# Cross-attention groups: another order of key selection, second score unit and value sums

## What was changed

It reorders the cross groups alone. TensorE gets a step of its own for them (`short_step`): keys of group n+2 are selected in the second quarter instead of the first; the second score unit is in the fourth quarter instead of the third, ahead of the turning of the maxima, and the first maxima unit of group n+2 comes behind that turning; the value sums of a group are done in the first quarter of the next group instead of in its own fourth, and those of the last group within the first expert. ScalarE takes the keys and makes the second exponential in the same new places. VectorE makes Qf ahead of the first maxima of n+2 instead of behind them.

```diff
-EXP_CHUNK = {"alibi": (2, 1, 2, 1), "cross": (0, 1, 1, 0), "late": (2, 2, 2, 2)}
+EXP_CHUNK = {"alibi": (2, 1, 2, 1), "cross": (0, 1, 0, 1), "late": (2, 2, 2, 2)}
...
@@ ScalarE, step(n)
+                crossing = group_of(n)[0] == "cross"
                 for j in range(4):
+                    if j == 1 and n + 2 < end and crossing:
+                        take_k(n + 2)
                     exps(n, j)
                     if j == 0 and n not in (0, LATE):
                         take_sums(n - 1)
-                    if j == 0 and n + 2 < end and group_of(n + 2)[0] != "alibi":
+                    if j == 0 and n + 2 < end and group_of(n + 2)[0] != "alibi" and not crossing:
                         take_k(n + 2)
...
@@ VectorE, step(n)
-                if n + 2 < end:
+                crossing = group_of(n)[0] == "cross"
+                if n + 2 < end and not crossing:
                     maxima(n + 2, 0, last=2)
                 if n + 1 < end:
                     finish_q(n + 1)
+                if n + 2 < end and crossing:
+                    maxima(n + 2, 0, last=2)
...
@@ TensorE
+            def short_step(n):
+                end = chain_end(n)
+                for j in range(4):
+                    if j == 1 and n + 2 < end:
+                        if n + 1 < end:
+                            maxima(n + 1, 2)
+                        select_k(n + 2)
+                    elif j < 3 and n + 1 < end:
+                        maxima(n + 1, j + 1)
+                    scores(n, j)
+                    if j == 0:
+                        of = n - 1
+                        for s in stages_of(group_of(of)[0], 3):
+                            sum_values(of, s)
+                    if j == 1:
+                        turn_sums(n - 1)
+                    if j == 3 and n + 1 < end:
+                        turn_maxima(n + 1, min(n + 3, end))
+                    if j == 3 and n + 2 < end:
+                        maxima(n + 2, 0)
+                    for use in batch_work(n, j):
+                        bring(use)
+                if n + 3 < end:
+                    pe.wait_ge(sm["qfin_done"], n + 2)
+                    select_q(n + 3)
...
             def step(n):
+                if group_of(n)[0] == "cross":
+                    short_step(n)
+                    return
...
@@ TensorE, moe(), first expert of the first row
+                            for s in stages_of("cross", 3):
+                                sum_values(LATE - 1, s)
+                        up(b, 2 * e + 1)
+                        if (b, e) == (0, 0):
                             turn_sums(LATE - 1)
-                        up(b, 2 * e + 1)
```

## The program it belongs to

```python
def _L0_xattn_ref(query, key, value, mask, wq, bq, wk, bk, wv, bv, wo, bo):
    B, S, D, H = (2, 256, 128, 16)
    DK = D // H
    ...
    q = _proj(query, wq, bq)
    k = _proj(key, wk, bk)
    v = _proj(value, wv, bv)
    scores = jnp.einsum('bhqd,bhkd->bhqk', q, k) / jnp.sqrt(jnp.float32(DK))
    scores = jnp.where(mask[:, None, :, :] == 0, -jnp.inf, scores)
    p_attn = jax.nn.softmax(scores, axis=-1)
    x = jnp.einsum('bhqk,bhkd->bhqd', p_attn, v)
    x = x.transpose(0, 2, 1, 3).reshape(query.shape[0], -1, H * DK)
    return jnp.einsum('bsd,ed->bse', x, wo) + bo
...
x = x + _L0_attn_ref(_layernorm(x, axis=-1), ...)
x = x + _L0_xattn_ref(_layernorm(x, axis=-1), ctx_1024, ctx_1024, mask_BxSxS2_ik0, ...)
x = x + _L0_ffn_ref(_layernorm(x, axis=-1), ...)
```

## Where the time went without the edit

| what | value |
|---|---|
| median of 3 runs | 1015.69 us (1014.3 to 1021.5) |
| profiled execution | 1014.74 us, span 1012.9 us |
| TensorE (PE) busy | 846.1 us, 84% of the span |
| VectorE (DVE) busy | 688.3 us, 68% |
| ScalarE (ACT) busy | 551.3 us, 54% |
| GpSimd (POOL) busy | 370.9 us, 37% |
| chain that ended last | PE 62%, DVE 19%, ACT 8%, POOL 5%, issue 4% |

### One profiled run, no edit

How to read it: one execution, slowest core, us unless ns; L and a number is a source line. 1 busy time by engine, 2 the same in 40 slices (tenths; PEclk the granted TensorE clock), 3 DMA queues, 4 the chain that set the end, 5 groups by cost and what they waited for, 6 DMA issues and landing times.

```text
span 1012.9 us, 17800 instructions
## 1 busy us (share of the span) xinstructions
PE 846.1 (84%) x7042; PEld 435.4 (43%) x7045; DVE 688.3 (68%) x1544; ACT 551.3 (54%) x798; POOL 370.9 (37%) x399
## 2 busy tenths in 40 slices
PE   2699999998878887999987799989899869797645
PEld 1255555555544445556655234333333323343324
DVE  4777777775555548788897777677777724545687
ACT  3255655555555544544553465647566557567444
POOL 2334334441333543200010556555656540220344
PEclk9799999999999989999999799999999988898857
DMA  8000000001000000000000000000000000000001
GB/s 281 21 1 2 1 1 2 2 1 48 1 1 2 1 1 2 1 1 2 1 1 1 1 2 1 1 1 2 1 1 2 2 1 1 0 0 0 1 1 42
DMA packets 3903, 10.94 MB, mean 11 GB/s; under 512 B 1110, under 2 KB 1622, under 8 KB 3491
## 3 DMA queue, kind: packets, MB, share of 16 engines
q1 hardware_dynamic: 3824, 9.83, 3.0%
HBM read 8.78 MB, written 1.05 MB: 10 GB/s over the span
## 4 chain that ended last, share of the span: by engine, by line
PE 62%; DVE 19%; ACT 8%; POOL 5%; issue 4%; DMA 1%; SPq 0%; POOLq 0%; ACTq 0%; DVEq 0%
PE sum_bank L1556 13%; PE ring_bank L1474 10%; PE pair_bank L1339 9%; PE pair_bank L1507 6%; DVE Mneg L1043 6%; PE ring_bank L1339 5%; PE sum_bank L1339 4%; PE sel_bank L1339 4%; ACT probs L688 2%; POOL ex L488 2%; DVE stats L910 2%; PE ring_bank L1565 2%; POOL probs L555 1%; PE pair_bank L1683 1%; PE pair_bank L1686 1%
## 5 line engine op out<-in xcount | busy, mean ns | idle before, releaser
L1043 DVE TENSOR_REDUCE Mneg<-ring_bank 128x1 f16<-128x512 f32 (+3 forms) x576 | 312.5, 576 | 105.3 <-PE ring_bank L1474 60.0
L688 ACT ACTIVATE probs<-pair_bank 128x1024 f32<-128x1024 f32 (+2 forms) x256 | 240.5, 970 | 128.5 <-PE pair_bank L1507 52.9
L503 POOL TENSOR_TENSOR probs<-Kf,c 128x2048 f16<-128x2048 f16 (+1 forms) x32 | 68.8, 2151 | 190.4 <-DVE Kf L1034 119.1
L547 POOL TENSOR_TENSOR diag<-probs,seen 128x256 f32<-128x256 f32 x128 | 92.7, 728 | 95.3 <-ACT probs L688 94.2
L1474 PE MATMUL ring_bank<-stage,Qr 128*128 128x512 f16 x256 | 96.0, 396 | 29.2 <-DVE Mneg L1043 21.7
L1474 PE MATMUL ring_bank<-probs,Qr 128*128 128x77 f16 (+4 forms) x512 | 98.8, 255 | 21.9 <-DVE Mneg L1043 13.2
L1556 PE MATMUL sum_bank<-probs,Vone 128*9 128x128 f32 (+4 forms) x1024 | 91.2, 439 | 8.4 <-ACT probs L688 6.7
L480 POOL TENSOR_TENSOR rstd<-rstd,half 128x4 f32<-128x4 f32 x24 | 24.3, 1012 | 167.3 <-DVE rstd L922 167.0
L1507 PE MATMUL pair_bank<-Qf,stage 128*128 128x512 f16 x256 | 76.5, 383 | 0.5 <-ACT probs L688 0.5
L743 ACT ACTIVATE probs<-pair_bank 128x512 f32<-128x512 f32 x72 | 42.7, 594 | 62.5 <-PE pair_bank L1339 62.4
L1507 PE MATMUL pair_bank<-Qf,probs 128*128 128x512 f16 (+4 forms) x320 | 74.7, 321 | 0.5 <-ACT probs L688 0.5
(11 more groups left out here) (272 smaller groups left out, 1696.4 us busy)
## 6 DMA issues: line engine op xcount, KB each, us to landing
stage<-w_split_dram SPq DMA_DIRECT2D x1, 2304.0 KB, 15.2
w<-w_down_dram SPq DMA_DIRECT2D x1, 1152.0 KB, 5.2
x<-x_in_dram SPq DMA_DIRECT2D x4, 256.0 KB, 3.5
out_dram<-x SPq DMA_DIRECT2D x4, 256.0 KB, 2.1
c<-k_dram SPq DMA_DIRECT2D x1, 641.0 KB, 6.7
diag<-pen_in_dram SPq DMA_DIRECT2D x1, 616.0 KB
w<-penT_in_dram SPq DMA_DIRECT2D x1, 616.0 KB
we<-w_slots_dram SPq DMA_DIRECT2D x1, 576.0 KB, 16.1
```

The costliest lines, as they stand in the source:

```text
L503: nc.gpsimd.tensor_tensor(alone_of(n)[:, :, 0:kw], Kf[:, n % 2, 0:kw].unsqueeze(1).to_broadcast([P, GH, kw]), c16[:, K_HEAD:K_HEAD + GH].u ...
L547: nc.gpsimd.tensor_tensor(diag[:, u], probs[:, u].rearrange("p (r c) -> p r c", r=2)[:, :, k * P:(k + 1) * P], seen[:].unsqueeze(1).to_bro ...
L688: nc.scalar.activation(probs[:parts, (i * units + u) % slots].rearrange("p (a b) -> p a b", a=2)[:, :, 0:width], pair[:, :, 0:width], ACT. ...
L1043: last_part = nc.vector.tensor_reduce(Mneg[:, i % 2, t:t + tiles, 32 * g + M_ROW], bank[:, c:c + tiles * w].rearrange("p (t k) -> p t k", ...
```

## Expected

No engine is full in the cross groups; TensorE's waits on round trips through other engines in fixed order bound them. Removing 12.5 us, less 4 and 2 coming back, saves 6.5 us: 1009 us, between 1003.5 and 1014.5.

## Measured

New time over old: 0.9851, so faster.

The kernel takes 1004.09 us (999.65 to 1004.71, 4 runs) against 1016.0 us before; the ratio is 0.9851, 95% interval 0.9815 to 0.9887. It is faster by 1.2% or about 12 us by the medians, by 1.5% by the ratio. The profiled execution took 1004.71 us with a span of 1002.9 us.

What follows compares the result with a forecast made beforehand.

Steps and rivals of the forecast that it cites:

- Two waits named: Cross groups, TensorE: waits for selected queries (Qr, 7.0 us) and for exponentials (5.5 us) should go, 12.5 us together.
- What comes back: Cross groups: turning meets the last reduction, query selection waits for Qf; 0.3 us a group, 4 us in 14 groups.
- The delay of the sums by ScalarE's normalisation: Each fourth group: normalisation (1.64 us) precedes the second exponential, delaying the next group's sums 0.8 us, about 2 us in all.
- the size of the removed waits: TensorE between 235 and 366 us: 7.0 us for Qr plus 5.5 us for exponentials, 12.5 us removed.
- What follows moves up with it: Behind the cross-attention stage: later work starts earlier by what the stage saves, 6.5 us.
- The strongest way to the other side: Cross groups: reduction, turning, Qf and next selection wait in series, 0.9 us or more a group; 12.5 us return, 1017 us.
- The layer-norm waits: Cross groups: TensorE's 6.2 us of waits for the reductions behind layer norm stay.

## Afterwards

### Why the prediction had the direction right and the size wrong

The forecast was 1009 us, a saving of 6.5 us. The measured medians are 1016.0 and 1004.09 us, a saving of about 12 us: inside the stated range of 1003.5 to 1014.5 us but at its edge, and by over 1%, which had a chance of 0.21.

**Main cause, shown.** TensorE's fixed order in the cross groups now has 1.05 us of ready work, the value sums of the group before, between query selection and key selection, and away from the exponentials that they read. With the sums alone put back into their own group's fourth quarter the kernel took 1017.82 us, no faster than before, and the four steps of a batch row at full clock 31.23 us, against 27.29 with the change and 30.53 before. With the key selection alone put back ahead of the sums, so that they no longer stand between the two selections, it took 1014.3 us and a row 30.27 us: the gain is gone too. So it takes both. The sums moved alone in the kernel before gave 1028.6 us; part of that loss is a granted clock that fell to about 0.7 in four of the 13 steps.

**Two waits named; right.** The forecast took out TensorE's wait for the selected queries (Qr) ahead of key selection and its wait for the exponentials ahead of the value sums. In 13 steps, from ScalarE's taking of the queries of group 18 to that of group 31, they were 8.3 and 6.3 us before and fell to nothing and 1.0 us. No other wait went.

**What comes back; right.** The forecast put 4 us on the turning of the maxima meeting the last reduction and on the query selection meeting Qf. Measured in the 13 steps: 2.0 us more for the reductions and 1.7 us for Qf, 3.7 us. The delay of the sums by ScalarE's normalisation, put at 2 us, measured 1.0 us (0.33 us in three steps). ScalarE's exponential there began at 330.84, 0.9 us after its scores, because the normalisation stood ahead of it. The Trainium skill, "PSUM — Partial Sum Buffer", section "Engine vs sequencer instructions", says that ScalarE's queue is strictly first in, first out; the trace agrees with that 0.9 us.

**The step that failed: the size of the removed waits.** The forecast put them at 7.0 + 5.5 = 12.5 us, from the rows in which the profile names Qr and the exponentials as what ended the wait. It left out 1.9 us that stand under the splitting of tokens (xTl) and 1.4 us that stand under the staging of values (Vone). These are the same two waits under the name of what happened to end last: key selection starts 0.14 or 0.15 us behind the end of Qr in all 13 steps, the sums 0.14 us behind the end of the exponential in each of the ten with a wait. With them the term is 15.8 us over the same window, and the forecast's own sum comes to 15.8 - 4 - 2 = 9.8 us instead of 6.5. Measured in the 13 steps, 14.6 us of waits went and 4.7 came, 9.9 us net. The stretch shrank by 11.6 us, 1.0 of it because the sums of its last group now stand behind its end.

**"What follows moves up with it"; left open.** At the turning ahead of the stage's last group the changed kernel led by 12.55 us. At the gates of the expert stage it led by 14.1 us, since the routing logits no longer stand behind the sums; 0.85 us of that is luck of the execution, as those sums took 1.90 us before, in a stretch at a mean granted clock of 0.61, and 1.05 at 1.00 after. At the end of the profiled executions the lead was 10.0 us; 1.7 us were lost where the granted clock of the changed kernel fell to 0.67 for work that had 1.00 before. These are single executions. The four runs of the changed kernel span 999.65 to 1004.71 us, those of the kernel before 1014.3 to 1021.5, and no run shows that the change itself loses time behind the stage.

**The strongest way to the other side; a real danger, avoided by the order.** It was that turning, Qf and the next selection stand in series, 0.9 us or more a group, at 1017 us. The changed kernel shows 0.24 us there. With the first maxima unit put back ahead of the turning, 7.2 us of waits for Qf stand in the 13 steps (up to 0.9 us each) and the kernel took 1012.1 us; with the sums moved alone, 7.4 us.

**The layer-norm waits; right.** The third group of each row was said to stay bound by the reductions behind the layer norm: its step went from 8.40 to 8.30 us.

### What to carry to other kernels

Where one engine is the limit but idles in short round trips, look for work whose inputs have long been ready and put it between the two ends of the longest round trip; then ask what the work covered in its old place, and move a smaller piece there. Sum waits by the instruction that waits, not by the name of what ended them: one and the same round trip stood here under two names. The test is the distance from the end of the suspected cause to the start behind the wait; here it was 0.14 or 0.15 us in every step. A move that loses alone (1028.6 us here) can be the one that the others need.

### What the runs showed of the hardware

Short waits cost more than their length when TensorE's granted clock falls behind them. In the kernel with the key selection put back, a fourth-group step took 9.30 us at a mean grant of 0.63 and another of the same work 6.65 us at 1.00. In the middle of the slow one the grant was 0.50, which is 1.2 of 2.4 GHz:

```profile
307.00:311.00 4.00, 4.00 (x26) 2.78 (x24) 1.36 (x4) 2.51 (x6) 2.97 (x6) 0.50 0.00 0
```

Ahead of it TensorE had waited 1.76, 0.25 and 0.50 us. The Trainium skill, "Advanced Engine Details and Errata", section "Clock Domains", says that the array's clock is gated to 1.2 GHz when idle; these steps agree in the level. In the row above that level stands while TensorE is busy throughout, behind those waits. But the same waits (1.75, 0.25 and 0.50 us) stood ahead of the step that kept 1.00, and the changed kernel kept 1.00 through its 13 steps behind 1.76 and 0.25 us. What decides it from one row to the next stays open here. Of the three fourth-group steps in the stretch the clock fell in none before or with the change (before, it fell just behind the stretch, at the last fourth-group step, after a wait of 1.76 us), in one with the maxima first, in two with the keys early and in three with the sums moved alone; with the sums put back it began to fall only at the end of the third; each fall cost 2.0 to 3.2 us where a step of the same kernel at full clock is there to compare.
